# Layer-0 rotations of the first two pairs all made by TensorE, the first pair's copied on for layer 1, and one 32-row visit moved into period 0

## The edit

All four layer-0 rotations of pairs 0 and 1 are now made by TensorE; the fifth rotation is gone, and what it gave comes from a visit of the 32-row matmuls in period 0 (joint with w.tc == 0), whose products GpSimd makes. Pair 1's layer 0 has an accumulator of its own, and its last two units stand behind the first chunk of stage 3 ("late"). ScalarE copies pair 0's four rotations from PSUM to x0rot (keep_turn), one block of 512 at a time in turns with VectorE, so these four are not loaded by DMA. The doubled copy of x is made ahead of the launch (xt has 64 rows), and the kernel no longer writes one. The 32-row weights come with their zeros in two loads, all by name w0j; the additions of the layer-0 weights go from VectorE to GpSimd. The layer-1 weights come in one load ahead of the first rotations by DMA. The diff, cut to its core:

```diff
-A0 = 5
+A0 = 4
 ...
-FIRST_CHUNKS0 = 3
 PE_ORDER = [("v", 0), ("g", 0), ("v", 1), ("v", 2), ("g", 1), ("v", 3), ("both", 4)]
 ...
+PE_ORDER_FIRST = [("v", 0), ("late", 0), ("g", 0), ("v", 1), ("v", 2), ("g", 1), ("v", 3), ("both", 4)]
 PE_ORDER0 = [("v", 0), ("v", 1)]
-TURNS = [4, 5]
-TURN_BUF = [[0, 1, 2, 0], [1, 2, 0, 1, 0]]
-PICK = [(0, 1), (2, 3), (4,)]
+TURN_BUF = [[0, 1, 2, 0], [1, 2, 2, 0]]
+TURNS = len(TURN_BUF[0])
+PICK = [(0, 1), (2, 3)]
 ...
         return 0
-    return (0, None, 0, 1, 2, 1)[k] if w.tc == 0 else (0, 1, 2, 0, 2, 1)[k]
+    return (0, None, 1, 0, 2, 1)[k] if w.tc == 0 else (0, 1, 2, 0, 2, 1)[k]
 ...
-            yield g, n * times if w.u is None else w.u * (n * 2 * PER_TRIP // NX) + n * times
+            landed = n * (times - 1 if slot == 0 and max(rots) < TURNS else times)
+            if w.u is not None or landed:
+                yield g, landed if w.u is None else w.u * (n * 2 * PER_TRIP // NX) + landed
 ...
-                eng.dma_start(x0rep[M * q:M * q + M, parity, :], xt[:, bass.ds(p * PAIRW, PAIRW)]).then_inc(rep_landed[parity], 16)
 ...
-                window = twice[Q * a0 + q:Q * a0 + q + M, bass.ds(p * PAIRW, PAIRW)]
+                window = xt[Q * a0 + q:Q * a0 + q + M, bass.ds(p * PAIRW, PAIRW)]
                 src = bass.AP(tensor=window.tensor, offset=window.offset, ap=[[N, M], [Q * N, na], [1, PAIRW]])
 ...
             load_rep(sp, 0, 0, range(2))
-            make_twice(0)
+            load_joint(0)
             load_rep(sp, 1, 1, range(2))
-            wait_twice(0)
-            for g in (2, 0):
-                load_group(sp, 0, 0, g, range(2))
-            make_twice(1)
             sp.dma_start(w_sb[1][:], w1).then_inc(w12_landed[1], 16)
-            for g in (1, 3, 4):
-                load_group(sp, 0, 0, g, range(2))
-            wait_twice(1)
+            for g in (2, 3, 4):
+                load_group(sp, 0, 0, g)
             for g in range(len(LOADS)):
-                load_group(sp, 1, 1, g, range(2) if g < 3 else range(Q))
-            make_twice(2)
+                load_group(sp, 1, 1, g)
             sp.dma_start(w_sb[2][:], w2).then_inc(w12_landed[2], 16)
-            make_twice(3)
-            sp.wait_ge(wj_zeroed, 1)
-            for j in range(4):
-                for blk in range(2):
-                    at = 32 * j + 16 * blk
-                    sp.dma_start(wj_sb[at:at + 16, :, K * blk:K * blk + K], w0j).then_inc(wj_landed, 16)
+            sp.wait_ge(zj_ready, 1)
+            sp.dma_start(wj_sb[64:128], w0j[64:128]).then_inc(wj_landed, 16)
             load_joint(1)
             sp.wait_ge(xk0_ready[0], 1)
             load_rep(sp, 2, 0)
-            wait_twice(2)
             for g in range(len(LOADS)):
                 load_group(sp, 2, 2, g)
-            make_twice(4)
 ...
-                wait_twice(p, u)
                 at = p if u is None else u * (2 * PER_TRIP) + p
                 load_rep(sp, at, p % 2)
                 for g in range(len(LOADS)):
                     load_group(sp, at, p % NX, g)
-                if u is not None or p + 2 < NPAIR:
-                    make_twice(p + 2, u)
 ...
-            nc.gpsimd.memset(w0_sb[:, 4, :], 0.0).then_inc(w0_zeroed, 1)
-            nc.gpsimd.memset(w0t_sb[:], 0.0).then_inc(w0_zeroed, 1)
+            nc.gpsimd.memset(w0t_sb[0:32, 0, :], 0.0).then_inc(w0_zeroed, 1)
+            pool.wait_ge(w0_zeroed, 1)
 ...
-            nc.gpsimd.memset(wj_sb[:], 0.0).then_inc(wj_zeroed, 1)
+            pool.wait_ge(w0_landed, 16 * 3)
+            nc.gpsimd.tensor_tensor(w0_sb[:], w0_sb[:], w0t_sb[:], ALU.add).then_inc(w0_summed, 1)
 ...
-            pool.wait_ge(x_landed[0][2], 16 * Q)
-            nc.gpsimd.tensor_tensor(zv[:, 2, 0, :], x0rot[:, 0, A0 - 1, :], x0rep[:, 0, :], ALU.mult).then_inc(unit4_made, 1)
+            pool.wait_ge(spread_made, 5)
+            pool.wait_ge(wj_landed, 16)
+            nc.gpsimd.tensor_tensor(wj_sb[0:64, 0, :], wj_sb[0:64, 0, :], wj_sb[0:64, 1, :], ALU.add).then_inc(wj_summed, 1)
+            pool.wait_ge(wj_summed, 1)
+            pool.wait_ge(xj_landed, 64)
+            nc.gpsimd.tensor_tensor(zj[0:64], xj[0:64, 0, :], xj[0:64, 1, :], ALU.mult).then_inc(zj_ready, 1)
+            pool.wait_ge(zj_ready, 1)
 ...
+                        if w.tc == 0 and k == 3 and c < 2:
+                            pool.wait_ge(turns_kept, 2 * (a0 + na))
 ...
-                pool.wait_ge(xj_landed, w.visits(128, 64))
-                if w.tc > 1:
-                    pool.wait_ge(joint_done, w.visits(4, -2))
+                pool.wait_ge(xj_landed, 128 if w.tc == 1 else w.visits(128, 128))
+                pool.wait_ge(joint_done, 2 if w.tc == 1 else w.visits(4, 0))
                 if w.tc == 1:
                     pool.wait_ge(zp_ready, pool_made(When(0), 5))
+                    pool.wait_ge(wj_landed, 32)
+                    nc.gpsimd.tensor_tensor(wj_sb[at, 0, :], wj_sb[at, 0, :], wj_sb[at, 1, :], ALU.add).then_inc(wj_summed, 1)
                 nc.gpsimd.tensor_tensor(zj[at], xj[at, 0, :], xj[at, 1, :], ALU.mult).then_inc(zj_ready, 1)
 ...
+                            dve.wait_ge(turns_kept, 2 * (a + na))
 ...
+                    if c == 0 and w.tc == 0 and k == 3:
+                        first_unit(1, 2)
+                        first_unit(1, 3)
                     if c == 0:
-                        if k >= 2 and not (w.tc == 0 and k == 3):
-                            sum_over_d(w, k - 2)
+                        if k >= 2:
+                            sum_over_d(w, 0 if w.tc == 0 and k == 3 else k - 2)
 ...
-                z = 3 * p + a // 2
+                z = vec_number(When(0), 2 * p, a // 2)
+                out = zv[:, z % NZV, a % 2, :]
                 dve.wait_ge(rep_landed[p], 16 * Q)
-                dve.wait_ge(turned, sum(TURNS[:p]) + a + 1)
-                x = turn_buf[TURN_BUF[p][a]][:, :]
+                dve.wait_ge(turned, TURNS * p + a + 1)
+                x, x0 = turn_buf[TURN_BUF[p][a]], x0rep[:, p, :]
                 if a % 2 == 0 and z >= NZV:
                     dve.wait_ge(zv_used, z + 1 - NZV)
-                i = nc.vector.tensor_tensor(zv[:, z % NZV, a % 2, :], x, x0rep[:, p, :], ALU.mult)
-                i.then_inc(half_made if a % 2 == 0 and a < A0 - 1 else zv_ready, 1)
+                if p == 0:
+                    nc.vector.tensor_tensor(out[:, 0:BLK], x[:, 0:BLK], x0[:, 0:BLK], ALU.mult).then_inc(block0_read, 1)
+                    if a < TURNS - 1:
+                        dve.wait_ge(turns_kept, 2 * a + 1)
+                    i = nc.vector.tensor_tensor(out[:, BLK:PAIRW], x[:, BLK:PAIRW], x0[:, BLK:PAIRW], ALU.mult)
+                else:
+                    i = nc.vector.tensor_tensor(out, x[:, :], x0, ALU.mult)
+                i.then_inc(half_made if a % 2 == 0 else zv_ready, 1)
 ...
+                for p, a in ((0, 0), (0, 1), (0, 2), (0, 3), (1, 0), (1, 1)):
+                    first_unit(p, a)
 ...
-            dve.wait_ge(wj_landed, 16 * 8)
-            nc.vector.tensor_tensor(wj_sb[:, 0, :], wj_sb[:, 0, :], wj_sb[:, 1, :], ALU.add).then_inc(wj_summed, 1)
 ...
+            def keep_turn(a):
+                act.wait_ge(turned, a + 1)
+                if a == TURNS - 1:
+                    unit_made(act, 0, a)
+                for blk in (1, 0):
+                    if blk == 0:
+                        act.wait_ge(block0_read, a + 1)
+                    nc.scalar.copy(x0rot[:, 0, a, BLK * blk:BLK * blk + BLK],
+                                   turn_buf[TURN_BUF[0][a]][:, BLK * blk:BLK * blk + BLK]).then_inc(turns_kept, 1)
             def first_period():
-                act.wait_ge(zv_ready, FIRST_CHUNKS0 - 1)
-                act.wait_ge(unit4_made, 1)
-                act.sem_inc(zv_ready, 1)
+                w = When(0)
+                for a in range(TURNS - 1):
+                    keep_turn(a)
+                keep_turn(TURNS - 1)
                 act.sem_inc(xk0_ready[0], 1)
-                relu(When(0), 0)
-                act.wait_ge(xk1_ready, 1)
+                relu(w, 0)
+                act.wait_ge(spread_done, 1)
                 for blk in range(2):
-                    last = nc.scalar.copy(half1[:, 0, BLK * blk:BLK * blk + BLK], last_two[:, BLK * blk:BLK * blk + BLK])
+                    last = nc.scalar.copy(half1[:, 0, BLK * blk:BLK * blk + BLK], xk0[0][:, BLK * blk:BLK * blk + BLK])
                 last.then_inc(half1_ready, 1)
-                act.wait_ge(twice_made[1], 32)
-                for g in range(3):
-                    load_group(act, 1, 1, g, range(2, Q))
-                act.wait_ge(zv_ready, 2 * FIRST_CHUNKS0)
+                unit_made(act, 1, 3)
                 act.sem_inc(xk0_ready[0], 1)
-                rest(When(0))
+                fill_xk1(w, 3)
+                rest(w)
 ...
-            act.wait_ge(w0_zeroed, 2)
-            act.dma_start(w0_sb[:, 0:4, :], w0[:, 0:4, :]).then_inc(w0_landed, 16)
```

(160 more changed lines are left out.)

14 lines of the change are left out of this document (2 added, 12 removed).

## The program it belongs to

```
x0 = embeddings                      # (2048, 32, 16): b, m, d
xk = x0
for W in (W0, W1, W2):               # W0 (32, 32, 64); W1, W2 (32, 64, 64)
    xk = relu(einsum('bmd,bhd,mhk->bkd', x0, xk, W))
    outs.append(sum(xk, axis=2))
return concatenate(outs, axis=1)     # (2048, 192)
```

## Baseline

| what | value |
|---|---|
| median of 3 runs | 1023.14 us (1021.53 to 1023.44) |
| the profiled execution | 1021.97 us, its span 1020.2 us |
| PE busy | 1014.1 us, 99% of the span, 4740 matmul records |
| DVE busy | 925.5 us, 91% |
| POOL busy | 890.8 us, 87% |
| ACT busy | 738.8 us, 72% |
| DMA | 166.94 MB, mean 164 GB/s |
| chain that ended last | PE 95%, DMA 3%, SPq 1% |

### Its profile

The page is one execution under the profiler, slowest core; times in us unless marked ns, Lnnn a source line. Parts: engine busy times, 40 slices in busy tenths (PEclk is TensorE's granted clock), DMA queues, the critical chain, the costliest instruction groups (busy, mean ns, idle before and its releaser), DMA issues.

```text
span 1020.2 us, 16373 instructions
## 1 busy us (share of the span) xinstructions
PE 1014.1 (99%) x4740; PEld 340.3 (33%) x4740; DVE 925.5 (91%) x520; ACT 738.8 (72%) x1244; POOL 890.8 (87%) x229
## 2 busy tenths in 40 slices
PE   9999999999999999999999999999999999999998
PEld 3333333333333333333333333333333333333332
DVE  6898998999989999899989989899898998999986
ACT  1776867777777768777687686786777767777772
POOL 6998979799797897978979799897989979899695
PEclk9999999999999999999999999999999999999999
DMA  9999395694947939389484985929769196792500
GB/s 269 266 246 242 95 232 133 150 215 107 233 110 176 223 95 234 84 200 216 102 190 106 218 198 125 235 52 224 174 152 243 41 226 149 174 211 68 121 0 9
DMA packets 70688, 166.94 MB, mean 164 GB/s; under 512 B 29280, under 2 KB 29536, under 8 KB 70624
## 3 DMA queue, kind: packets, MB, share of 16 engines
q1 hardware_dynamic: 68800, 162.13, 68.5%
q10 hardware_dynamic: 1824, 4.20, 1.4%
HBM read 164.69 MB, written 9.96 MB: 171 GB/s over the span
## 4 chain that ended last, share of the span: by engine, by line
PE 95%; DMA 3%; SPq 1%; POOL 0%; issue 0%; DVE 0%; ACT 0%; POOLq 0%
PE acc L764 68%; PE last_two L764 26%; DMA x0rot<-x_twice 2%; DMA x_twice<-xt 1%; PE acc L796 1%; SPq L253 1%; POOL zp L412 0%; SPq L275 0%; SPq L246 0%; DVE sums L457 0%; ACT act_sb L592 0%; DVE rows L463 0%; PE xk L796 0%; PE last_two L796 0%; POOLq L409 0%
## 5 line engine op out<-in xcount | busy, mean ns | idle before, releaser
L412 POOL TENSOR_TENSOR zp<-x0rot,half 128x2048 f32<-128x2048 f32 x192 | 871.6, 4576 | 113.3 <-ACT half L607 105.5
L493 DVE TENSOR_TENSOR zv<-x0rot,xk 128x2048 f32<-128x2048 f32 x316 | 709.8, 2280 | 72.7 <-ACT xk L607 58.2
L764 PE MATMUL acc<-zv,w_sb 128*64 128x512 f32 x2160 | 562.7, 592 | 0.1
L764 PE MATMUL acc<-zp,w_sb 128*64 128x512 f32 x1152 | 354.0, 593 | 0.0
L607 ACT COPY half<-act_sb 32x512 f32<-32x512 f32 x504 | 310.6, 616 | 9.3 <-POOL zp L412 2.2
L764 PEld LDWEIGHTS acc<-zv,w_sb 128*64 128x64 f32 x2160 | 180.7, 137 | 362.5 <-issue 346.1
L607 ACT COPY xk<-act_sb 32x512 f32<-32x512 f32 x504 | 292.6, 581 | 6.4
L764 PE MATMUL last_two<-zv,w_sb 128*64 128x512 f32 x880 | 224.6, 592 | 0.2 <-POOL zp L412 0.2
L493 DVE TENSOR_TENSOR zv<-x0rot,last_two 128x2048 f32<-128x2048 f32 x64 | 146.0, 2281 | 0.0
L764 PEld LDWEIGHTS acc<-zp,w_sb 128*64 128x64 f32 x1152 | 107.5, 137 | 110.5 <-issue 107.9
L592 ACT ACTIVATE act_sb<-acc 128x512 f32<-128x512 f32 x58 | 34.7, 598 | 133.0 <-PE acc L764 105.4
(11 more groups left out here) (39 smaller groups left out, 104.7 us busy)
## 6 DMA issues: line engine op xcount, KB each, us to landing
x0rot<-x_twice SPq DMA_DIRECT2D x374, 256.0 KB, 8.0
x0rot<-x_twice SPq DMA_DIRECT2D x250, 128.0 KB, 8.4
x0rep<-xt SPq DMA_DIRECT2D x124, 128.0 KB, 2.7
x_twice<-xt SPq DMA_DIRECT2D x64, 128.0 KB, 10.5
xj<-xt SPq DMA_DIRECT2D x60, 64.0 KB, 3.6
x0rot<-x_twice ACTq DMA_DIRECT2D x10, 256.0 KB, 12.5
out<-rows SPq DMA_DIRECT2D x124, 12.0 KB, 7.3
w_sb<-w SPq DMA_DIRECT2D x2, 512.0 KB, 15.9
```

Source lines behind the costliest of these rows:

```text
L412: i = nc.gpsimd.tensor_tensor(zp[:, z % NZP].rearrange("p a c -> p (a c)").rearrange("p (a c) -> p a c", a=na), x0rot[:, slot, a0:a0 + na, ...
L493: i = nc.vector.tensor_tensor(zv[:, z % NZV].rearrange("p a c -> p (a c)").rearrange("p (a c) -> p a c", a=na), x0rot[:, slot, a:a + na, c ...
L764: last = [nc.tensor.matmul(out[K * blk:K * blk + K, :], lhsT, rhs[blk], start=first, stop=end) for blk in range(2)]
```

## Forecast, written ahead of the run

Saturated TensorE bounds the kernel after the opening: layer-1 matmuls 3.5 us earlier, less 1.9 us for late units and up to 1 us starvation, plus some 1 us from waits, gives 1.5 to 3 us: 1020.9 us, range 1018.8 to 1023.0.

## On the chip

New time over old: 0.998, so close to no change.

The changed kernel takes 1020.65 us, the median of 16 runs (1020.01 to 1021.14); the kernel before takes 1022.33 us on the same chip (1021.53 to 1023.44, 16 runs). The ratio is 0.998, 95% interval 0.9972 to 0.9987: 1.7 us or 0.16% by the medians.

The account below looks back on a forecast made before the run.

Parts of the forecast that it names:

- Only the opening can move the end: Long loop: TensorE busy 320.00 of 320.00 us, only DMA traffic changes, so the end moves with the first layer-1 stage's finish.
- TensorE's work taken off comes off the end: Opening: TensorE, saturated from the first layer-1 stage, has net 1.9 us less work.
- The size of the work: TensorE's opening: two units less 1.9 us, one rotation less 0.6 us, the added 32-row visit about 0.6 us back.
- The table load on the chain: Start of the opening: a table load of 1.28 us comes ahead of ScalarE's first copy, so onto the chain.
- The handovers between VectorE and ScalarE: Pair 0's four products, each in two halves with a handover, some 1.4 us apiece; then some 4.5 us of further steps.
- VectorE will starve TensorE for up to a microsecond: First layer-1 stage: VectorE makes both late units' products ahead of its second chunk, costing TensorE up to another microsecond.
- Fewer waits on loads give back 1 us: Opening: GpSimd's 1.48 us wait should vanish; that and fewer waits on loads give back some 1 us.
- The way to the other side: Opening: slower handovers and late 32-row weights put the relu 2 to 3 us later, 1025.5 us; chance of slower 0.07.

## Review

### Why the prediction was right, and where its steps were wrong

The forecast was 1020.9 us, 2.2 us below the 1023.14 us that was known of the kernel before (three runs). 1020.65 us was measured, 1.7 us below that kernel's 1022.33 us (16 runs). So the time came out nearer than the gain, because the kernel before itself measured 0.8 us lower; that is luck. The range, 1018.8 to 1023.0 us, held the kernel before as well. The odds leaned a little (0.51) to a gain of over 0.2%; by the medians it is 0.16%.

The sum owes something to luck too. Until pair 0's layer 2 the gain is made up of 4.37 us by the earlier start of pair 0's layer 1, less 1.71 us for the two late units inside it and 1.0 us lost there, plus 0.17 us in pair 1's layer 1 (14.11 us before, 13.94 after): 1.83 us. Forecast were 3.5 us for the first and some 1 us for the last, so two errors of 0.9 and 0.8 us cancelled.

**The main cause.** The opening stood under two limits of nearly equal height, TensorE's work and the loads of rotations, and the change lowers both. Leaving the fifth layer-0 rotation of the first two pairs out of the kernel before, which takes an estimated 2.4 us of work or more off TensorE (two units at 0.93 us, a third of the 2.80 us that three took, and a rotation at no less than 0.57 us, half of the 1.14 us that two took), moved the time by nothing (1022.97 us against 1022.89, ratio 1.0002): TensorE waited for products that waited for loads. Having the doubled copy of x made ahead of the launch, which takes the loads out of the way, gave no gain either (1023.84 us, ratio 1.0008). Both together took 1020.83 us, ratio 0.9978. In the changed kernel the keeping of pair 0's rotations carries the loads' side: with these 2 MB loaded again on the same queue, and ScalarE's copies still made but unread, the kernel took 1028.29 us.

Some ends stay open. With the doubled copy alone the fifth rotation's load came later and cost TensorE 1.43 us, so what the loads alone were worth is read from a stretch and not from a time: from pair 0's layer 1 to its layer 2 it takes 27.86 us before and 27.49 with the doubled copy, 0.37 us less. This compares one execution with another, and that of the kernel before (1021.97 us) lies 0.4 to 1.0 us below its medians, so the two limits are level within about a microsecond and no closer. No run put TensorE's work back into the changed kernel; that it counts there is inferred from the kernel before. And the kernel with both edits loads the 2 MB that the changed kernel keeps, from two queues, and took about as long as the changed kernel; whether that one would need the keeping with two queues was not tried.

**Only the opening can move the end.** Right: the lead is 1.83 us when pair 0's layer 2 starts at 49.81 us and 1.8 us at the end of the span; the loop holds 1502 records in 320 us after 1500.

**TensorE's work taken off comes off the end.** This step failed as an argument, though its sum came out. The prediction took TensorE for saturated, and gave the loads no say over what work taken off it is worth, only some 1 us of waits to give back; but the chain that ended last in the kernel before runs through a load up to 43.26 us. The run without the fifth rotation shows that the same work taken off alone is worth nothing.

**The size of the work.** The 32-row visit was priced at 0.6 us, half of what eight records of rotations take. It took 1.06 us: its four records start at 13.67 us, the next at 14.73 us. Halving was the error, and the timeline of TensorE in the kernel before had the price, as four records of a rotation alone take 1.06 us to the next start there:

```profile
8.01 1.13 PE L817 MATMUL xk<-x0rep,pick 32*128 32x512 f32 x4
9.07 2.07 PE L824 MATMUL acc<-zv,w_sb 128*64 128x512 f32 x8
```

With this term alone put right, 1.4 us of work is gone rather than 1.9.

**The table load on the chain.** Its 1.28 us were forecast ahead of ScalarE's first copy. Wrong: ScalarE did it at 4.64 us, while idle, and was done 0.36 us before its first copy could start; in the kernel before it stood behind a wait, at 14.06 us. The Trainium skill (ScalarE: Activation LUTs, What ACT_TABLE_LOAD costs) measures about 1283 ns for the load itself; the trace agrees with 1.28 us.

**The handovers between VectorE and ScalarE.** Counted at 1.4 us a product, measured at 1.2 (the halves start 0.60 us apart, at 6.36 and 6.96 us). What follows up to the first layer-1 product (last unit, visit, relu, two spreads) was counted at 4.5 us and took 5.7: VectorE's last product of pair 0 ends at 11.27 us, and the layer-1 product starts at 16.97. The visit has 0.5 us of that miss. With the table load off the chain and the handovers shorter, the product still came earlier than the 18 us forecast, and its matmuls at 19.41 us where 20.3 was.

**VectorE will starve TensorE for up to a microsecond.** The size was right, the cause mostly not. Pair 0's layer 1 with the two late units takes 16.46 us (19.41 to 35.87). The stage alone took 13.75 us before (23.78 to 37.53) and the units take 1.71 us (21.15 to 22.86), so 1.0 us is lost. The larger part is ScalarE's: the units put inside the stage end pair 1's layer 0 late, so its relu runs at 23.10 us, only 0.63 us earlier than before (23.73 us), while the stage starts 4.37 us earlier; sixteen copies last until 33.5 us, and VectorE's product until 35.8. With two of the copies left out the same stretch took 15.90 us, 0.56 us less. The rest is some 0.4 us, most of it likely VectorE's: the group of 16 records at 24.58 us takes 3.75 us to the next start at 28.33, where the same group took 3.44 before (27.23 to 30.67).

**Fewer waits on loads give back 1 us.** Too much. GpSimd's 1.48 us wait did vanish, but it had held TensorE up by far less: from pair 0's layer 1 to its layer 2 the kernel before needs 27.86 us, and 27.49 us with the loads out of the way, so 0.37 us was all there was to win between these executions; 0.17 us came of it. And GpSimd still waits 0.91 us for pair 1's rotations, until 41.65 us (43.48 before), after 2 MB less of loads than before. A likely reason, which no run isolates, is the rate: see the last section.

**The way to the other side**, 32-row weights that land late, did not occur: the visit's records follow the last unit of pair 0 without a gap, at 13.67 us.

### What to carry to other kernels

A saturated engine and a chain that runs through something else can both be right: then the two limits are about level, and each must be lowered for the other's saving to count. Before one is priced, ask what the second would set as the end with the first taken away. Work put later into a stage to let that stage start earlier has its own readers: follow them to the next stage (here a relu and sixteen copies), and not only to the engine that does the work. A load that is brought forward lands in front of another; look who waits for that one.

### What the runs showed of the hardware

In these traces the loads of rotations moved faster while two queues held them than while one did. From 15 to 28 us, the DMA view of the kernel with both edits, where SyncE's (q1) and ScalarE's queue (q10) hold x0rot loads from the same doubled x, and then that of the changed kernel, where SyncE's alone does (packets, MB, share of 16 engines):

```profile
DMA packets 1266, 4.06 MB, mean 312 GB/s; under 512 B 279, under 2 KB 279, under 8 KB 1265
...
q10 hardware_dynamic: 632, 2.02, 51.5%
q1 hardware_dynamic: 633, 2.02, 51.4%
```

```profile
DMA packets 891, 2.92 MB, mean 225 GB/s; under 512 B 181, under 2 KB 181, under 8 KB 890
...
q1 hardware_dynamic: 890, 2.90, 103.6%
```

In both, the 16 engines count as busy throughout, at 312 and 225 GB/s. Within the kernel with both edits the rate falls to 240 GB/s from 36 to 40 us, where ScalarE's queue is empty. But a queue alone is not always so slow: in the kernel before SyncE's alone moved 316 GB/s from 40 to 45 us, with another mix of transfers. No run changed the queues alone, so the cause stays open.

The Trainium skill (DMA: Bandwidth & Descriptors, Issuing engines are not separate DMA queues) says that starting DMAs on several engines saves only the time to issue them. The 312 and 225 GB/s do not agree with that, as far as a comparison of two kernels can tell.

At 312 GB/s the 2 MB that the change no longer loads take some 6.7 us, at 225 GB/s some 9.3 (estimates from these two rates). What the change saved in bytes it may partly have lost in rate: GpSimd's wait for pair 1's rotations ends at 41.65 us in the changed kernel, at 42.33 in the kernel with both edits, which loads these 2 MB, and at 43.48 in the kernel before.
